# A deformable convolution's patch table, stored as whole rows of both halves instead of twice in 512-byte pieces

**Profiler page.** One profiled execution on the slowest core, in us unless ns is written; L12 is line 12 of the kernel. 1 busy time (PEld: TensorE's weight loads), 2 busy tenths in 40 slices (PEclk: granted clock), 3 DMA queues, 4 the chain that ended last, 5 costly groups with the idle time before them and its releaser, 6 DMA issues.

```text
span 355.1 us, 4760 instructions; the slowest of 8 cores (349.1 to 355.1 us)
## 1 busy us (share of the span) xinstructions
PE 256.0 (72%) x1488; PEld 208.3 (59%) x1488; DVE 278.9 (79%) x577; ACT 170.0 (48%) x406; POOL 187.4 (53%) x183
## 2 busy tenths in 40 slices
PE   2979999999999999999999399541134651225654
PEld 0557988999889998899998273230112321122443
DVE  0579999899999999999995755589986676666884
ACT  1368799876898668878885611110010010100112
POOL 4353356432564322334341105888788788877880
PEclk9999999999999999999999699955555585558698
DMA  7375010000100001000000194555645556565561
GB/s 169 133 196 194 2 35 0 1 2 4 33 0 2 0 4 33 2 0 3 1 2 0 28 231 125 166 160 166 185 141 158 161 149 175 153 180 167 146 203 55
DMA packets 14440, 31.63 MB, mean 89 GB/s; under 512 B 1838, under 2 KB 7696, under 8 KB 14416
## 3 DMA queue, kind: packets, MB, share of 16 engines
q0 software_dynamic: 6480, 21.24, 20.7%
q1 hardware_dynamic: 7936, 10.10, 11.0%
HBM read 27.02 MB, written 3.13 MB: 85 GB/s over the span
## 4 chain that ended last, share of the span: by engine, by line
PE 40%; POOL 29%; issue 10%; DVE 8%; DMA 5%; ACT 4%; SPq 2%; POOLq 0%; DVEq 0%; ACTq 0%
POOL patch L1206 29%; PE ps L523 14%; PE ps L464 9%; PE ps L456 9%; SPq L374 2%; DMA x_own<-in_x 2%; PE ps L393 2%; DVE e_lo L946 2%; PE ps L406 2%; DVE nmax L928 1%; DMA patch_table<-stage 1%; PE ps L408 1%; PE ps L407 1%; ACT e_sb L741 1%; PE ps L436 1%
## 5 line engine op out<-in xcount | busy, mean ns | idle before, releaser
L1206 POOL DMA_INDIRECT patch<-patch_table,idx x81 | 106.2, 1312 | 40.0 <-issue 24.4
L1162 POOL TENSOR_SCALAR a_sb<-e_sb,rden 128x640 f32<-128x640 f32 x72 | 58.0, 805 | 93.1 <-DVE rden L936 93.0
L621 PE MATMUL ps<-w,samp 128*128 128x128 f32 x81 | 21.4, 388 | 77.9 <-DVE samp L1129 77.8
L753 ACT ACTIVATE e_hi<-ps 128x256 fp32r<-128x256 f32 (+1 forms) x144 | 60.4, 438 | 24.7 <-PE ps L464 21.2
L1118 DVE TENSOR_TENSOR patch<-patch,wts 128x2048 f32<-128x2048 f32 (+2 forms) x29 | 47.8, 1647 | 29.6 <-DMA patch<-patch_table,idx 29.6
L946 DVE TENSOR_TENSOR e_lo<-ps,e_hi 128x256 fp32r<-128x256 f32 (+1 forms) x144 | 65.8, 483 | 6.4 <-ACT e_hi L753 4.4
L464 PE MATMUL ps<-w,a_sb 128*128 128x128 f32 x360 | 67.3, 273 | 0.5 <-DVE e_lo L946 0.4
L621 PEld LDWEIGHTS ps<-w,samp 128*128 128x128 f32 x81 | 12.5, 188 | 88.4 <-DVE samp L1129 85.9
L823 ACT ACTIVATE cols<-ps 128x512 f32<-128x512 f32 (+2 forms) x29 | 13.6, 469 | 104.1 <-PE ps L621 103.9
L741 ACT ACTIVATE e_sb<-ps,nmax 128x576 f32<-128x576 f32 x72 | 53.2, 739 | 5.6 <-DVE nmax L928 5.4
L456 PE MATMUL ps<-phi,theta 128*128 128x288 f32 x288 | 52.9, 306 | 3.0 <-DMA phi<-phi 1.9
(11 more groups left out here) (98 smaller groups left out, 350.2 us busy)
## 6 DMA issues: line engine op xcount, KB each, us to landing
x_rest<-in_x SPq DMA_DIRECT2D x6, 576.0 KB, 9.6
patch<-patch_table,idx POOLq DMA_INDIRECT x81, 3.7
phi<-phi SPq DMA_DIRECT2D x4, 288.0 KB, 3.0
patch_table<-stage SPq DMA_DIRECT2D x6, 192.0 KB, 5.0
patch_table<-stage SPq DMA_DIRECT2D x4, 256.0 KB, 5.5
x_own<-in_x SPq DMA_DIRECT2D x1, 576.0 KB, 8.2
wd<-in_w_conv SPq DMA_DIRECT2D x1, 576.0 KB, 8.8
x_own<-in_x SPq DMA_DIRECT2D x1, 384.0 KB, 6.9
```

The costliest lines, as they stand in the source:

```text
L621: tr = pe.transpose(ps[:, col_bank(n, i), (k - k0) * CH:(k - k0 + 1) * CH], samp[:, n % NCH, k, :], ident)
L753: act.activation(e_hi[:, u % 2, k0:k1, span], ps[:, turned_bank(n, part), 0:(k1 - k0) * CH].rearrange("p (k n) -> p k n", n=CH), ACT.Copy) ...
L1162: pool.tensor_scalar(a_sb[:, n % 4, :].rearrange("p (h m) -> p h m", h=2), with_twin(e_sb[:, n % 4, :]), rden[:, n % 4:n % 4 + 1], 0.0, AL ...
L1206: pool.indirect_dma_start(patch[:, n % NCH, k].rearrange("p j o -> p (j o)"), None, patches, bass.IndirectOffsetOnAxis(ap=idx[:, n * KK + ...
```

**Timings so far.**

| | before |
|---|---|
| median of the runs | 358.82 us |
| the profiled execution: its own time, its span | 356.87 us, 355.1 us |
| busy: PE, DVE, POOL, ACT | 256.0, 278.9, 187.4, 170.0 us |
| hardware-queue DMA over the span | 7936 packets, 10.10 MB |
| gathers (software queue) | 6480 packets, 21.24 MB |
| share of the chain that ended last, by GpSimd's gather line | 29% |
| share of the chain, by the table's store: issue, landing | 2%, 1% |

**Reference program.**

```python
# layer 0: non-local block
g_x   = maxpool2x2(conv1x1(x, Wg, bg)).reshape(B, Ci, -1)
phi_x = maxpool2x2(conv1x1(x, Wp, bp)).reshape(B, Ci, -1)
theta = conv1x1(x, Wt, bt).reshape(B, Ci, -1)
a = softmax(einsum('bcn,bcm->bnm', theta, phi_x), axis=-1)
y = einsum('bnm,bcm->bcn', a, g_x).reshape(B, Ci, H, W)
x = batchnorm_train(conv1x1(y, Ww, bw), gamma, beta) + x
# layer 1: modulated deformable 3x3 convolution
om   = conv3x3(x, w_off, b_off)               # 18 offsets and 9 masks per pixel
cols = bilinear_gather(x, hg + ky + off_y, wg + kx + off_x) * sigmoid(om[:, 18:])
out  = relu(bn(einsum('bckhw,ock->bohw', cols, w) + b))
```

**Change tried.** The table is stored once. A group's columns go to the partitions in consecutive runs: with n tiles in the group, partition p gets the n consecutive table rows from p * n on, so TensorE turns columns with a step of n. Each group is turned twice, from column t0 * 128 for the left half and from 49 columns on for the right half, into two PSUM banks (38 transposes for 19); ScalarE copies every left half, VectorE every right half (six copies each for three), into `stage` with both halves side by side; one DMA per group stores n * 1 KB per partition (six stores for twelve). The PSUM banks of a group are used again two groups later, after both copies. The row pieces of the normalization end up to one row later, since a group now needs 49 columns more.

```diff
-ROW_ENDS = [min(H + 1, -(-end * CH // PW)) for end in TABLE_ENDS]
+ROW_ENDS = [min(H + 1, -(-(end * CH + PW) // PW)) for end in TABLE_ENDS]
...
-        zeros = sb("zeros", [PW, C])
+        zeros = sb("zeros", [PW, 2 * C])
...
-        stage = sb("stage", [CH, TT, C])
+        stage = sb("stage", [CH, TT, 2, C])
...
-        TAB_BANK = (0, 1, 2, 3, 0, 1)
+        TAB_BANK = ((0, 1), (2, 3))
...
-            sp.dma_start(table[0:PW, 0:C], zeros[:, :]).then_inc(gaps_stored, 16)
-            sp.dma_start(table[TT * CH:TROWS, C:2 * C], zeros[:, :]).then_inc(gaps_stored, 16)
+            sp.dma_start(table[0:PW, :], zeros[:, :]).then_inc(gaps_stored, 16)
...
-                sp.wait_ge(*tab_copied_of(g))
-                for j, row in ((0, PW), (1, 0)):
-                    sp.dma_start(table[row + t0 * CH:row + t1 * CH, j * C:(j + 1) * C]
-                                 .rearrange("(q p) e -> p q e", p=CH), stage[:, t0:t1]).then_inc(tab_stored[g], 16)
+                for below in range(2):
+                    sp.wait_ge(tab_copied[below], g + 1)
+                sp.dma_start(table[PW + t0 * CH:PW + t1 * CH, :].rearrange("(p q) e -> p (q e)", p=CH),
+                             stage[:, t0:t1].rearrange("p q j e -> p (q j e)")).then_inc(tab_stored[g], 16)
...
-                for h in range(g):
-                    if TAB_BANK[h] == TAB_BANK[g]:
-                        pe.wait_ge(*tab_copied_of(h))
-                for t in range(t0, t1):
-                    tr = pe.transpose(ps[:, TAB_BANK[g], (t - t0) * C:(t - t0 + 1) * C], xp[:, t * CH:(t + 1) * CH], ident)
-                tr.then_inc(tab_done, 1)
+                for below in range(2):
+                    if g >= 2:
+                        pe.wait_ge(tab_copied[below], g - 1)
+                    at = t0 * CH + below * PW
+                    columns = xp[:, at:at + (t1 - t0) * CH].rearrange("p (n q) -> p q n", q=t1 - t0)
+                    for q in range(t1 - t0):
+                        tr = pe.transpose(ps[:, tab_bank(g, below), q * C:(q + 1) * C], columns[:, q, :], ident)
+                    tr.then_inc(tab_done, 1)
...
             def copy_table(g):
...
-                act.wait_ge(tab_done, g + 1)
-                act.activation(stage[:, t0:t1, :], ps[:, TAB_BANK[g], 0:(t1 - t0) * C].rearrange("p (q e) -> p q e", e=C),
-                               ACT.Copy).then_inc(tab_copied[0], 1)
+                act.wait_ge(tab_done, 2 * g + 1)
+                act.activation(stage[:, t0:t1, 0, :], ps[:, tab_bank(g, 0), 0:(t1 - t0) * C]
+                               .rearrange("p (q e) -> p q e", e=C), ACT.Copy).then_inc(tab_copied[0], 1)
...
             for g in range(NGRP - 1):
                 affine(g)
-                if g == 2:
-                    copy_table(0)
-            for g in range(2, NGRP, 2):
+                if g >= 2:
+                    copy_table(g - 2)
+            for g in range(NGRP - 3, NGRP):
                 copy_table(g)
...
-                dve.wait_ge(tab_done, g + 1)
-                dve.tensor_copy(stage[:, t0:t1, :], ps[:, TAB_BANK[g], 0:(t1 - t0) * C].rearrange("p (q e) -> p q e", e=C))\
-                    .then_inc(tab_copied[1], 1)
+                dve.wait_ge(tab_done, 2 * g + 2)
+                dve.tensor_copy(stage[:, t0:t1, 1, :], ps[:, tab_bank(g, 1), 0:(t1 - t0) * C]
+                                .rearrange("p (q e) -> p q e", e=C)).then_inc(tab_copied[1], 1)
...
-            pool.wait_ge(gaps_stored, 2 * 16)
+            pool.wait_ge(gaps_stored, 16)
             for g in range(NGRP):
-                pool.wait_ge(tab_stored[g], 2 * 16)
+                pool.wait_ge(tab_stored[g], 16)
```

More of the change, by code:

```diff
@@ L305, in table_tiles, with tab_bank @@
             return ((0,) + TABLE_ENDS)[g:g + 2]
-        def tab_copied_of(g):
-            return tab_copied[g % 2], g // 2 + 1
+        def tab_bank(g, below):
+            return TAB_BANK[g % 2][below]
         def set_of(n):
@@ L603, in turn_offsets @@
                 pe.wait_ge(om_ready, PIECE_OF_SET[i])
-                for h in range(NGRP):
-                    if TAB_BANK[h] == OMT_BANK[i]:
-                        pe.wait_ge(*tab_copied_of(h))
+                for below in range(2):
+                    for g in range(2):
+                        if tab_bank(g, below) == OMT_BANK[i]:
+                            pe.wait_ge(tab_copied[below], NGRP)
                 for c in range(c0, c1):
@@ L1036, in _ @@
                     mask_halo(0, 0, P_TOP)
-                if g == 2:
-                    copy_table(1)
-            for g in range(3, NGRP, 2):
+                if g >= 2:
+                    copy_table(g - 2)
+            for g in range(NGRP - 3, NGRP):
                 copy_table(g)
```

**Outcome.** New time over old: 0.9952, so close to no change.

| | before | after |
|---|---|---|
| median, 22 runs each | 357.20 us | 354.86 us |
| ratio after to before, 95% interval | | 0.9952 (0.9930 to 0.9974) |
| the profiled execution: its own time, its span | 356.87 us, 355.1 us | 356.93 us, 354.8 us |
| busy: PE, DVE, POOL, ACT | 256.0, 278.9, 187.4, 170.0 us | 257.8, 280.6, 189.1, 171.5 us |
| hardware-queue DMA over the span | 7936 packets, 10.10 MB | 3688 packets, 10.10 MB |

The ratio is taken from runs in which no die was slowed, the medians from all runs. Clear of its interval, the change saves 0.48%, 1.7 us of 357.2 (0.9 to 2.5 us). The two profiled executions happen to take the same time; they differ in which core is slowest and in when its data came, so the stage is compared from an event of its own: the last `DVE stats` row, the end of the attention.

What follows compares the result with a forecast made beforehand. The prediction had the table's last store bound the first gather before and the indices after, at 214.1 against 214.71 us: 0.6 us gained out of 358.8. It forecast 357.6 us, range 354.5 to 360.8.

Steps and rivals of the forecast that it cites:

- the indices would take over: At the first gather: after the change the indices decide, at 214.1 us against the table's 214.71, 0.6 us gained.
- TensorE turns every column twice: On TensorE before the first offset convolution: 38 transposes for 19, the 19 more taking 3.4 to 5.3 us.
- what the table alone could give back: Before the first gather: last store's landing at 214.71 us less indices ready at 211.08, 3.6 us.
- about 3 us: On TensorE: added transposes not hidden in waits for rows move the convolution's copy to about 211.3, indices to 214.1 us.
- The prices: TensorE's old transposes: 1.12 us for four early, 0.55 us for three later, so 0.28 and 0.18 us each.
- The last store: End of the table stage: last table copy ends near 210.6 us, its store lands near 213.7, indices at 214.1.
- The backlog: Table stores: the backlog holding the last landing for 5.11 us should go, leaving about 2.6 us of landing.
- six large pieces as cause enough: Table stores to DRAM: six stores of 2 to 4 KB per partition should remove the backlog.
- The strongest way to slower: TensorE's stepped column reads at half speed: indices at about 220 us, kernel 363 us; slower by over 2%: 0.04.

**Why the prediction was right, and which step missed.**

**The outcome.** It forecast no change beyond 2% and a small gain, 357.6 us in a range of 354.5 to 360.8. Its sum gives 0.6 us, all from the table stage, which is 358.2 us from the 358.8 that it started at; the other 0.6 us of its figure has no term. Measured: 354.86 us, inside but 0.4 us above the low end, and a gain of 1.7 us (0.9 to 2.5). Part of the distance is the starting point: over 22 runs the kernel before took 357.20 us and not 358.82.

**The main cause of the gain.** The table's store no longer holds the first gather. Before, it landed last on all eight cores; after, the first indices come last on all eight. With nothing but the stores put back to 512-byte pieces, the landing was last again on all eight cores, the first gather came 1.11 us later (19.54 in place of 18.43 us behind the statistics, medians of eight cores), and the kernel took 0.9985 of before in place of 0.9952, an estimated 1.2 of the 1.7 us (the intervals, 0.9954 to 1.0015 and 0.9930 to 0.9974, overlap). In kind this was forecast: the chain of before named the landing, and it said that the indices would take over.

**Why so little.** This, too, was forecast in kind: TensorE turns every column twice, in front of the convolution that gives the indices. With the second turn left out the first gather came 1.45 us earlier than in the changed kernel and the kernel took 0.9892 of before. So the change gives part of its gain back on TensorE. That is a least figure, as there the landing came last again on seven of eight cores.

**Two sizes were off, and they cancel.** The forecast took what the table alone could give back from the slowest core's trace, 3.6 us between the ready indices and the landing. On the seven other cores it was 2.0 to 2.5 us, 2.2 us as the median of all eight. It then took off about 3 us for TensorE, where the median core lost 1.8 us (index row's end 15.7 us behind the statistics before, 17.5 us after). 3.6 - 3.0 and 2.2 - 1.8 are both about half a microsecond, and the stage (from the last statistics row to the first gather) gave 0.5 us on the median core (18.95 to 18.43). That the forecast's 0.6 us agrees is luck. On the slowest cores of the two profiles, where the 3.6 us was true, the stage gave 1.9 us (20.53 to 18.64).

**The step that missed** is the size of that term: "about 3 us" for the shift of the convolution and the indices. From the end of the attention (its last statistics row) to the end of the index row it went from 15.95 us (195.13 to 211.08) to 17.77 us (194.79 to 212.56), 1.8 us and not 3. The prices (0.28 us early, 0.18 us late) came from dividing a row's duration by its count, and that duration runs to the modelled end of the row's last matmul, 0.42 us behind its start, over which the next one starts. From start to start an extra transpose costs less: 0.213 us at a granted clock of 0.50, 0.11 to 0.12 us inside a group at 1.00. The 13 early transposes before also left waits for rows, the longest of 0.57 us, which the extra ones fill: 13 and the gaps between them took 3.70 us before (200.54 to 204.24) and 26 took 5.28 us after, so 13 more cost 1.58 us; two groups of three grew from 0.48 us to 0.89 us each. And the first part of the convolution, now later, fell into time at full clock: its eight matmuls took 1.02 us where they had taken 1.46 (204.24 to 205.70). 1.58 + 0.41 + 0.41 - 0.44 is 1.96 us, near the 1.89 us by which TensorE's stretch from its first transpose to the convolution's copy grew (7.77 to 9.66 us). The granted clock by stretches, TensorE of the slowest core (columns: stretch and its us, busy us and instructions, granted clock, DMA share, GB/s). Before:

```profile
203.00:204.00 1.00, 0.81 (x4) 0.50 0.28 75
204.00:205.00 1.00, 1.00 (x6) 0.50 0.96 263
205.00:206.00 1.00, 1.00 (x9) 0.91 1.08 261
```

After:

```profile
203.00:204.00 1.00, 1.00 (x6) 0.50 0.32 119
204.00:205.00 1.00, 1.00 (x8) 0.67 0.99 390
205.00:206.00 1.00, 1.00 (x10) 1.00 0.19 73
```

Both kernels start this stretch at 0.50 (1.2 GHz), after TensorE had idled for over 5 us, and reach 1.00 (2.4 GHz) in it; after the change more of the transposes and less of the convolution lie in the slow part.

**The store.** The last store was to land 0.4 us ahead of the indices. On the slowest core it was issued at 209.5 us, and its stores land 2.1 to 2.8 us after their issue, so it was there at 212.3 at the latest, ahead of the indices at 212.56. The backlog is gone as forecast. But the forecast took six large pieces as cause enough. With whole rows of 1 KB stored once, without the column step, no gain could be measured: 0.9983 of before (0.9955 to 1.0010), the last landing 3.7 to 5.0 us and last on every core. The column step is what makes the runs long and puts each partition's pieces next to each other in DRAM, and that pays: with the step kept and each store cut in two so that its pieces are 1 KB again, the first gather came 18.71 us behind the statistics in place of 19.66, and the kernel took 0.9970 of before (0.9937 to 1.0003). The Trainium skill, page "DMA: Bandwidth & Descriptors", section "Why small descriptors are slow (HBM only)", gives a fixed cost of about 3 cycles per packet beside one cycle for 32 bytes, and 32 bytes of metadata per descriptor. An estimate from that page's cycles is 19 for 512 bytes in place of 16, 19% overhead, against 2 to 5% for 2 to 4 KB. The measured step from 512-byte pieces to runs of 2 to 4 KB, both in run order, is larger: from 17.4 to 24.5 GB/s per DMA engine, 41%.

**The strongest way to slower** was that TensorE reads columns 2 to 4 elements apart at half speed. It does not: at a granted clock of 0.50 a transpose takes 0.213 us from start to start with the step and without it, and at 1.00 a group of six takes 0.96 us with it and 0.87 us without, a tenth more. In all the indices came 0.3 us later by it (17.5 against 17.2 us behind the statistics).

**What stays open.** Of the 1.7 us, the stage explains 0.5 us by the two profiles (18.95 to 18.43), and 0.9 us when the mean of sixteen cores with the old store form (19.35 us) is set against sixteen with the new (18.46 us). The interval reaches down to 0.9 us, so no second cause is needed. Two were tried: the larger tensors and later row pieces alone gave 0.9990 (0.9951 to 1.0029), and with the zero rows of the changed kernel stored in two halves again the gain remained (0.9937, 0.9905 to 0.9969). A share from the scatter of the old landing, which counts more for the slowest of eight cores, is argued and not shown.

**What to carry to other kernels.**

Where a store's landing ends a stage, look at the next wait behind it before sizing the gain: here it came 2.0 to 2.5 us earlier on seven cores and 3.6 us on the slowest, and 1.8 us of that was used up by the work that the better store asked of TensorE. Read that room on every core, since the slowest core's can be the exception. Let each partition write one long, contiguous run, and if a run can't be had, let its pieces at least follow each other in DRAM. Price more instructions on a pipelined engine by start-to-start times at the clock of their stretch, not by a row's duration over its count.

**What the runs showed of the hardware.**

- Piece length and address order count separately for stores to DRAM. 2.49 MB took 161 us of DMA packet time, summed over 16 engines, in 512-byte pieces in tile order (neighbouring pieces of a partition 128 rows apart), 143 us with the same pieces in run order, 147 us in 1 KB pieces in tile order, 119 us in run order, and 102 us in runs of 2 to 4 KB (core 3 each). The number of stores differs too between the 1 KB cases, six in tile order and twelve in run order, and the longest runs have six.
- In tile order the rate differs from core to core (13.1 to 15.5 GB/s per engine in 512-byte pieces, 16.5 to 18.8 in 1 KB), in run order it is nearly the same on all eight (17.4 to 17.5 in 512-byte pieces, 20.8 to 21.0 in 1 KB, 24.4 to 24.7 in runs of 2 to 4 KB).
- TensorE turns columns with a step of 2 to 4 float32 elements as fast as neighbouring ones at a granted clock of 0.50 (0.213 us from start to start). At 1.00 the step costs a tenth (0.96 against 0.87 us for six with a step of 3).
- The clock rose while TensorE did nothing but these transposes: after the change it was 0.50 until 204 us and 0.67 between 204 and 205, and the first other matmul began at 205.34. The Trainium skill, page "TensorE: Matmul & The Clock Gate", section "Part 4: PE-mode transpose", says of transpose-mode instructions that the full clock does not engage for them; the trace names these instructions MATMUL on float32, does not show whether that mode is on in them, and shows the full clock coming under them, so for these transposes the trace decides.
